# A graph layer with routed FFN on one core: reordering the opening, and moving the router's sum of products one step ahead

## Chip, cores and metric

One Trainium2 chip, one core. The metric is the device time of one execution in microseconds. The median of three runs before the change is 588.78 us (588.38 to 588.81).

## The reference, cut to what matters

x has 8 batches of 1024 nodes by 128 features, adj 8 masks of 1024 by 1024.

```
xn  = layernorm(x)
h   = relu(bn1(conv1x1(xn)));  x_conv = relu(bn2(conv17(h)) + xn)
s   = xn @ w_se.T + b_se                       # 3 coordinates a node
A   = exp(-dist(s, s)) * adj;  x_nmp = A @ relu(xn @ w_msg.T + b_msg)
gru = GRU cell(input = [x_conv, x_nmp], state = xn)
x1  = x + gru
w   = layernorm(x1) @ wr + br                  # router weight of each node
y   = FFN (gelu, 128-512-128) of the 511 nodes with the largest w, times w, put at their rows
out = x1 + (y + layernorm(x1))
```

All of it is float32. BN parameters and biases are inputs, so scale and shift are worked out in the kernel.

## The kernel before, in words

**Work and order.** Everything is unrolled and written by hand for five engines, which run their own streams and meet at semaphores: PE (TensorE), DVE (VectorE), ACT (ScalarE), POOL (GpSimd) and SP (SyncE, which only issues DMAs). A queue executes in the order written, so an instruction that waits holds all that stands behind it. The kernel loops over the batches b = 0 to 7. `step(b, q, first, last)` on ACT, DVE and POOL, and its counterpart on PE, does one batch: the convolution and the distance operands, then the adjacency of 16 steps u (eight node tiles t by two halves h), then the gates. What belongs to the batch before (candidate, blend, router) stands between. The selection of b-2 (ranking by counting, L1116 to L1123) and the scatter of the chosen rows (L570, one indirect DMA a tile, from POOL) run inside the adjacency of b.

**Precision.** A float32 matmul is done as three products of fp32r parts (`three`, L1343 to L1345): ACT writes the rounded hi part, DVE the remainder (lo). Weights are split in `PIECES`, each a pair of raw and split columns: `hi_of_weights` on ACT (L821), `lo_of_weights` on DVE (L978), each counted by wH_ok and wL_ok, which PE waits for. The order in which ACT takes them is HI_ORDER.

**The opening** (batch 0). DVE takes the moments (L918 to L938), POOL raises the variance to the power -0.5 (L480, `inv_std`), DVE normalises (L944), PE transposes (L1352), ACT copies out xT and xTH (L791, L792), DVE makes xTL (L989). PE runs the 1x1 convolution and the embedding (twelve products of 512 columns). DVE works out BN and gate parameters (`parameters`, L962 to L972). The convolution of 17 taps is split into even and odd phases, which need sums and pair sums of taps: S and SC are summed by DVE (L1150, L1152), WEC and WOC by POOL (L542, L544). The operands are differences of the ReLU output (L664, tile hab): DVE makes L997 and L998 with ACT's hi (L672, L682) and its own lo (L1003, L1007), POOL makes L597, L587 and L588. On PE, conv_common writes one group to a bank N (from SC, operand ZB) and then C (from S, operand ZEF1), conv_even and conv_odd follow, then the adjacency starts with `front(0, 0)`: a D matmul (L1459, distance operands U and V from DVE L1060) and four transposes of the mask (L1465).

**The adjacency.** In each step PE does D and M, and the products N (L1488) of the step three before; ACT takes the exponential (L770), DVE multiplies with the mask (L1092, `weigh`), which the transposes two steps later wait for. Small work is hung on steps: `conv_sum` and `conv_lo` of the convolution (L1075, L1079), statistics of batch b+2 (L918, L924), normalising b+1, and for the batch before `node_weights` (L1103, the sum of the router's products that POOL made at L523, and L1106, which writes the weights into R). PE spreads those weights to a bank with `row_of_weights` (L1441, eight transposes) behind step 14, in the last batch behind 13.

**Loads.** SP sends x(0), constants, the first weights, the taps, x(1), the gate weights (into the adjacency's tile, which is still free), then 3 MB of adjacency 0 and, once all weights are split (wL_ok 5), the 1 MB that lies where the gate weights were; then x(2), x(3) and seven blank rows.

```
PIECES = [(raw_w[:, 0:W_IH], wall[:, :, 0:W_IH]),
          (raw_t[:, taps(0, KO + KQ + 1)], wc2[:, :, taps(T_S, KO + KQ + 1)]),
          (raw_p[:, :], wc2[:, :, taps(T_WEC, 2 * KQ)]),
          (raw_t[:, taps(T_WE - T_S, 2 * KO)], wc2[:, :, taps(T_WE, 2 * KO)]),
          (raw_w[:, W_IH:], wall[:, :, W_IH:])]
```

Of the kernel before, what the change touches and what calls it, by code (L numbers as in the profile page):

```python
# [22 lines left out]
P = 128  # L23
# [29 lines left out]
LAG = 3  # L53
W_AT, W_LAST = 13, 12
# [88 lines left out]
def build(nc, x, adj, vectors, weights, conv2_w, const, out):  # L143
    ctx = ExitStack()
    with ctx:
# [23 lines left out]

        bmsg = col(V_MSG, D)  # L170
# [45 lines left out]
        raw_w = flat[:, 0:N_W]  # L216

        Xs = flat[:, 0:NXS * TH * ROW].rearrange("p (s c r) -> p s c r", s=NXS, c=TH)
        xflat = xall[:, :, :, :].rearrange("p s t d -> p (s t d)")
        g = [[xflat[:, j * HALF:(j + 1) * HALF] for j in range(HT)],  # L220
# [26 lines left out]
        N_PARAM = 10  # L247
        T0_FREE = N_W // N
# [17 lines left out]
        stats1, rstd_ok, xn_ok = sem("stats1"), sem("rstd_ok"), sem("xn_ok")  # L266
# [83 lines left out]
        def taps(at, n):  # L350
# [8 lines left out]
        W_FIRST, W_SUMS, W_PAIRS, W_TAPS, W_GATES = range(5)  # L359
        HI_ORDER = (W_FIRST, W_TAPS, W_SUMS, W_PAIRS, W_GATES)  # L360
# [38 lines left out]
        def _(sp):  # L399
# [11 lines left out]
            def load_adj0(t0, t1, pieces):  # L411

                if pieces:
                    sp.wait_ge(wL_ok, pieces)
                sp.dma_start(adjb[:, t0:t1, :], adj_v[0][:, t0:t1]).then_inc(adj0_in, 16)
# [26 lines left out]
            load_adj0(T0_FREE, T, 0)  # L442
            load_adj0(0, T0_FREE, W_GATES + 1)
            for b in range(2, NX):
                load_x(b)
            sp.wait_ge(blank_ok, 2)
            for b in range(NXS):
                sp.dma_start(sel[b][HALF - 1:HALF, :], blank[:, :]).then_inc(blank_out, 16)
            for b in range(B):
                if b > 0:  # L450
                    store_base(b - 1)
                    if b + NX - 1 < B:
                        load_x(b + NX - 1)
                if b < B - 1:
                    load_adj(b + 1)
# [18 lines left out]
        def _(pool):  # L474
# [3 lines left out]
            def inv_std(b):  # L478
                wait(pool, agg, b, 1, 1)
                nc.gpsimd.tensor_tensor(rstd[:, :], ve[:, :], col(V_EXP, T), ALU.pow).then_inc(rstd_ok, 1)  # L480
# [49 lines left out]
            inv_std(0)  # L530
# [3 lines left out]
            pool.wait_ge(vec_in, 16)  # L534

            for n, (vv, tt) in enumerate(((V_V1, V_T1), (V_V2, V_T2))):
                nc.gpsimd.tensor_scalar(col(tt), col(vv), EPS, None, ALU.add).then_inc(prep_pool, 1)
                pool.wait_ge(prep_pool, 2 + 2 * n)
                nc.gpsimd.tensor_tensor(col(tt), col(tt), col(V_EXP), ALU.pow).then_inc(prep_pool, 1)
            pool.wait_ge(c2_in, 16)  # L540
            pool.wait_ge(xTL_ok, NH)
            nc.gpsimd.tensor_tensor(raw_p[:, 0:KQ * D], RAW_E[:, 0:KQ * D], RAW_E[:, KQ * D:],  # L542
                                    ALU.add).then_inc(pair_w, 1)
            nc.gpsimd.tensor_tensor(raw_p[:, KQ * D:], RAW_O[:, 0:KQ * D], RAW_O[:, KQ * D:],  # L544
                                    ALU.add).then_inc(pair_w, 1)

            def row_numbers(b, q):

                if b < 2:
                    pool.wait_ge(wL_ok, W_TAPS + 1)  # L550
# [106 lines left out]
        def _(act):  # L657
# [87 lines left out]
            def normalise2(b, q, ts):  # L745

                if ts[0] == 0:
                    wait(act, rstd2_ok, b, 1, 1)
                    wait(act, x1_ok, b, NH, NH)
                    if b == 0:  # L750
                        act.wait_ge(wL_ok, W_TAPS + 1)
# [10 lines left out]
            def exps(b):  # L762

                for u in range(NU):
# [10 lines left out]
                    if u == 4:  # L775
                        conv_hi(b, 0)
                    if u == 9:
# [48 lines left out]
            hi_of_weights(W_TAPS)  # L826
            act.wait_ge(sum_w, 2)
            hi_of_weights(W_SUMS)
# [821 lines left out]
```

## Time and profile before

| what | value |
|---|---|
| median of three runs | 588.78 us (588.38 to 588.81) |
| the profiled execution: its own time, its span | 590.15 us, 588.3 us |
| busy PE, DVE, ACT, POOL | 93%, 81%, 60%, 45% of the span |
| chain that ended last | PE 62%, DVE 22%, issue 6%, ACT 5%, another core or an unknown queue 3%, DMA 1% |
| granted TensorE clock, mean | 0.991 |
| DMA moved | 54.52 MB, mean 93 GB/s |

A span is the time from the first to the last record of the core; the execution's own time holds what lies around it. Starts are given in us from the span's start. A row of a timeline stands for one or several instructions of one line, and the brackets at its end tell how long the engine was idle before it and what ended that. The chain is followed back from the last instruction through what released each step.

### The profile page before, as it was taken

The numbers are of one execution on the slowest core, as the hardware profiler recorded it, in microseconds if no ns is written. First come the engines' busy times: TensorE is split into PE (matmuls) and PEld (weight loads), VectorE is DVE, ScalarE is ACT, GpSimd is POOL, SyncE is SP. The second block draws the span as 40 slices with busy tenths as digits, with TensorE's granted clock in tenths as the row PEclk, the third lists the DMA queues.
The fourth block names the chain that finished last, engine by engine and source line by source line (L and its number), as shares of the span: only waits on it lengthen the run. The fifth ranks groups of instructions, "written<-read, shape, count | busy, mean of one in ns | idle before, by whom it ended". The sixth has DMA issues, their size and how long they took to land.

```text
span 588.3 us, 9022 instructions
## 1 busy us (share of the span) xinstructions
PE 548.3 (93%) x2956; PEld 418.9 (71%) x2956; DVE 479.2 (81%) x1064; ACT 352.5 (60%) x613; POOL 265.3 (45%) x347
## 2 busy tenths in 40 slices
PE   2789999999999899998999899989998998899996
PEld 2686689678966797678767896779667965666663
DVE  5896469689996989889997989699959987988722
ACT  3655666866685477567574748556854773455552
POOL 3522243524367234824474445543642347337552
PEclk9899999999999989999999899999999999999999
DMA  8440610081008200550047001710063003602111
GB/s 290 166 145 2 237 49 2 13 299 48 1 10 280 105 2 1 160 234 1 1 105 289 1 2 45 259 55 1 8 231 122 1 0 109 208 14 80 33 40 58
DMA packets 33355, 54.52 MB, mean 93 GB/s; under 512 B 2114, under 2 KB 23067, under 8 KB 33182
## 3 DMA queue, kind: packets, MB, share of 16 engines
q1 hardware_dynamic: 29726, 48.42, 23.6%
q0 software_dynamic: 3584, 5.54, 2.7%
q8 instruction: 23, 0.38, 0.3%
q14 instruction: 22, 0.18, 0.1%
HBM read 44.21 MB, written 13.43 MB: 98 GB/s over the span
## 4 chain that ended last, share of the span: by engine, by line
PE 62%; DVE 22%; issue 6%; ACT 5%; another core or an unknown queue 3%; DMA 1%; POOL 0%; DVEq 0%; ACTq 0%; POOLq 0%
PE N L1488 15%; PE M L1465 9%; PE N L1586 5%; PE C L1343 5%; PE D L1459 5%; PE C L1344 5%; PE C L1345 5%; DVE junk L1122 4%; DVE junk L1116 3%; PE N L1343 2%; DVE junk L1123 2%; DVE ga L1026 2%; PE N L1344 2%; PE N L1345 2%
## 5 line engine op out<-in xcount | busy, mean ns | idle before, releaser
L770 ACT ACTIVATE tr<-D 128x512 f32<-128x512 f32 x128 | 76.2, 596 | 80.7 <-PE D L1459 74.5
L1459 PE MATMUL D<-V,U 128*128 128x512 f32 x128 | 89.3, 698 | 1.5 <-DMA adjb<-in_adj 1.5
L1465 PEld LDWEIGHTS M<-cst,adjb 128*128 128x128 f32 x512 | 63.9, 141 | 35.1 <-issue 22.0
L1465 PE MATMUL M<-cst,adjb 128*128 128x128 f32 x512 | 76.8, 273 | 0.2 <-DVE tz L1092 0.2
L570 POOL DMA_INDIRECT sel<-R,ridx x56 | 57.1, 1020 | 16.0 <-issue 15.6
L1488 PE MATMUL N<-ga,msgF 128*128 128x512 f32 x128 | 64.2, 594 | 0.0
L1488 PE MATMUL N<-tz,msgF 128*128 128x512 f32 x128 | 64.2, 594 | 0.0
L1343 PE MATMUL C<-zR,wc 128*128 128x256 f32 x208 | 61.2, 294 | 0.0
L1344 PE MATMUL C<-zR,wc 128*128 128x256 f32 x208 | 59.3, 285 | 0.0
L1345 PE MATMUL C<-zR,wc 128*128 128x256 f32 x208 | 59.1, 284 | 0.0
L514 POOL TENSOR_TENSOR ga<-xT,gn 128x512 f32<-128x512 f32 x16 | 21.3, 1332 | 79.3 <-ACT gn L815 79.1
L1092 DVE TENSOR_TENSOR ga<-tr,M 128x512 f32<-128x512 f32 x64 | 43.6, 681 | 15.9 <-ACT tr L770 9.7
L1122 DVE TENSOR_SCALAR_CACHE_REDUCE junk<-W,R 128x1024 bf16<-128x1024 f32 (+3 forms) x64 | 51.6, 807 | 4.2 <-ACT W L732 3.6
L1092 DVE TENSOR_TENSOR tz<-tr,M 128x512 f32<-128x512 f32 x64 | 43.6, 683 | 9.1 <-ACT tr L770 6.5
L616 POOL TENSOR_TENSOR wk<-tz,xT 128x512 f32<-128x512 f32 x8 | 12.5, 1560 | 72.5 <-DVE tz L1020 72.5
L1343 PE MATMUL N<-zR,wc 128*128 128x256 f32 x112 | 34.2, 305 | 11.6 <-DVE zR L1003 11.1
L1459 PEld LDWEIGHTS D<-V,U 128*128 128x128 f32 x128 | 24.3, 190 | 24.6 <-ACT tr L770 18.1
L1116 DVE TENSOR_SCALAR_CACHE_REDUCE junk<-W,R 128x128 bf16<-128x128 f32 (+6 forms) x56 | 41.3, 738 | 0.0
L1344 PEld LDWEIGHTS C<-zR,wc 128*128 128x128 f32 x208 | 40.2, 193 | 0.0
L1343 PEld LDWEIGHTS C<-zR,wc 128*128 128x128 f32 x208 | 40.1, 193 | 0.0
L1345 PEld LDWEIGHTS C<-zR,wc 128*128 128x128 f32 x208 | 40.1, 193 | 0.0
L581 POOL DMA_INDIRECT out<-xn,adjb x28 | 28.4, 1013 | 20.7 <-DVE xn L1272 14.0
(238 smaller groups left out, 1514.8 us busy)
## 6 DMA issues: line engine op xcount, KB each, us to landing
adjb<-in_adj SPq DMA_DIRECT2D x7, 4096.0 KB, 14.2
adjb<-sel SPq DMA_DIRECT2D x7, 516.0 KB, 7.1
xall<-in_x SPq DMA_DIRECT2D x7, 512.0 KB
out<-R SPq DMA_DIRECT2D x7, 512.0 KB
adjb<-in_adj SPq DMA_DIRECT2D x1, 3072.0 KB, 16.7
R<-in_conv_w SPq DMA_DIRECT2D x1, 1088.0 KB, 7.9
adjb<-in_adj SPq DMA_DIRECT2D x1, 1024.0 KB, 5.0
sel<-R,ridx POOLq DMA_INDIRECT x56
```

Source lines behind the costliest of these rows:

```text
L570: nc.gpsimd.indirect_dma_start(sel[b], bass.IndirectOffsetOnAxis(ap=ridx[:, q, t:t + 1], axis=0), R[:, q, t, :], None, bounds_check=KEEP - ...
L770: nc.scalar.activation(E[:, u % NE, :], Db[u % NH][:, :], ACT.Exp, scale=-1.0).then_inc(exp_ok, 1)
L1092: TT(A[u % NA], E[:, u % NE, :], Mb[u % NH][:, :], ALU.mult).then_inc(A_ok, 1)
L1116: TS(junk[:, t % 2, 0:t * P], W[:, 0:t * P], R[:, q, t, R_W:R_W + 1], None, ALU.is_ge, ALU.add, accum_out=acc[:, 0, t:t + 1])
L1122: TS(junk[:, k, t * P:N], W[:, t * P:], w, None, ALU.is_gt, ALU.add, accum_out=acc[:, 1, t:t + 1])
L1343: MM(out_, wgt(0), hi, start=start, stop=False)
L1344: MM(out_, wgt(0), lo, start=False, stop=False)
L1345: return MM(out_, wgt(1), hi, start=False, stop=stop)
L1459: MM(Db[h][:, :], U[:, t * P:(t + 1) * P], V[:, half(h)], start=True, stop=True).then_inc(d_ps, 1)
L1465: i = TR(Mb[h][:, k * P:(k + 1) * P], adjb[:, h * TH + k, t * P:(t + 1) * P], ident)
L1488: MM(Nb[h][:, :], msgF[:, t, :], A[v % NA], start=t == 0, stop=t == T - 1).then_inc(nm_ps, 1)
L1586: i = MM(Nb[p][:, :], wf2[:, j, :], g[p][j], start=j == 0, stop=j == HT - 1)
```

## The change

It does two things.

**The opening.** PIECES becomes eight: S and SC apart, even (W_WE) and odd taps (W_WO) apart, the gate weights apart by input (W_IN) and state (W_STATE). The lo halves of SC and S come behind the first operands; those of the gates go into the first adjacency behind weigh 7 and 9 (ACT: behind exp 5 and 7), and so do the gate parameters (behind weigh 8). The BN parameters are computed for both norms at once and before lo xT. POOL raises the first variance in two halves, and makes its pair sums in the first step, behind its first difference. Raw gate weights lie in the slots of x(2) and x(3), so adjacency 0 is one DMA of 4 MB that waits for nothing, and x(2) and x(3) are loaded once all eight pieces are split. PE runs four matmuls on a zeroed tile ahead of all else.

**The router.** In batches 1 to 6 `node_weights` goes from step 12 to 11 (in the last from 11 to 10), and `conv_lo(b, 1)` from 11 to 12 in all.

```diff
-                  (raw_t[:, taps(0, KO + KQ + 1)], wc2[:, :, taps(T_S, KO + KQ + 1)]),
+                  (raw_t[:, taps(T_SC - T_S, KQ + 1)], wc2[:, :, taps(T_SC, KQ + 1)]),
+                  (raw_t[:, taps(0, KO)], wc2[:, :, taps(T_S, KO)]),
                   (raw_p[:, :], wc2[:, :, taps(T_WEC, 2 * KQ)]),
-                  (raw_t[:, taps(T_WE - T_S, 2 * KO)], wc2[:, :, taps(T_WE, 2 * KO)]),
-                  (raw_w[:, W_IH:], wall[:, :, W_IH:])]
+                  (raw_t[:, taps(T_WE - T_S, KO)], wc2[:, :, taps(T_WE, KO)]),
+                  (raw_t[:, taps(T_WO - T_S, KO)], wc2[:, :, taps(T_WO, KO)]),
+                  (raw_w[:, W_IH:W_HH], wall[:, :, W_IH:W_HH]),
+                  (raw_w[:, W_HH:], wall[:, :, W_HH:])]
+        HI_ORDER = (W_FIRST, W_WE, W_SC, W_S, W_PAIRS, W_WO, W_IN, W_STATE)
...
-            load_adj0(T0_FREE, T, 0)
-            load_adj0(0, T0_FREE, W_GATES + 1)
-            for b in range(2, NX):
-                load_x(b)
+            load_adj0()
             sp.wait_ge(blank_ok, 2)
...
+            sp.wait_ge(wL_ok, len(PIECES))
+            for b in range(2, NX):
+                load_x(b)
...
+            def inv_std0():
+                pool.wait_ge(agg, 1)
+                for h, done in ((0, rstd0_ok), (1, rstd_ok)):
+                    ts = slice(h * TH, (h + 1) * TH)
+                    nc.gpsimd.tensor_tensor(rstd[:, ts], ve[:, ts], col(V_EXP, TH), ALU.pow).then_inc(done, 1)
...
                 differences(b, 0)
+                if first:
+                    pairs_of_taps()
                 differences_of_e(b)
...
-            hi_of_weights(W_TAPS)
-            act.wait_ge(sum_w, 2)
-            hi_of_weights(W_SUMS)
-            act.wait_ge(prep_dve, N_PARAM)
+            hi_of_weights(W_WE)
+            act.wait_ge(prep_dve, N_PARAM_1)
...
                 hi_of_odd(b, 0, hab[:, 1, :], ab_ok, NH, NH)
                 if first:
+                    act.wait_ge(sum_w, 2)
+                    hi_of_weights(W_SC)
+                    hi_of_weights(W_S)
+                hi_of_pair(b, 0, EF1, 0)
+                if first:
                     act.wait_ge(pair_w, 2)
                     hi_of_weights(W_PAIRS)
...
+            parameters()
             lo_of_weights(W_FIRST)
             lo_of_xT(0, 0)
-            parameters()
...
-            lo_of_weights(W_SUMS)
...
                 lo_of_odd(b, 0, hab[:, 1, :], ZB)
+                if first:
+                    lo_of_weights(W_SC)
+                    lo_of_weights(W_S)
                 lo_of_pair(b, 0, EF1, ZEF1)
...
-                    if u == 11:
+                    if u == 12:
                         conv_lo(b, 1)
+                    if first and u == 8:
+                        gate_parameters()
+                    if first and u in (7, 9):
+                        lo_of_weights(W_IN if u == 7 else W_STATE)
...
-                    if not first and u == 12 - last:
+                    if not first and u == 11 - last:
                         node_weights(b - 1, 1 - q)
...
+            def warm_up():
+                pe.wait_ge(prep_dve, 1)
+                for _ in range(N_WARM):
+                    MM(N1[:, :], hab[:, 0, 0:P], hab[:, 1, 0:HALF], start=True, stop=True)
```

The rows of an engine's queue, before and now (line numbers of the changed file are 13 to 22 higher from the middle on). DVE in the opening, from the last parameter to the lo half of the even taps, before; vec holds parameters, R the raw taps, W the raw pair sums, wc the split ones, zR the operands:

```order
L972 TENSOR_SCALAR vec<-vec 128x1
L1150 TENSOR_TENSOR R<-R 128x1024
L1152 TENSOR_TENSOR R<-R 128x512
L978 TENSOR_TENSOR wc<-R,wc 128x1664
L997 TENSOR_TENSOR tr<-hab 128x260
L998 TENSOR_TENSOR tr<-hab 128x260
L1003 TENSOR_TENSOR zR<-hab,zR 128x260
L1007 TENSOR_TENSOR zR<-tr,zR 128x520
L978 TENSOR_TENSOR wc<-W,wc 128x1024
L1044 TENSOR_TENSOR msgF<-D,vec 128x512 x2
L1003 TENSOR_TENSOR zR<-junk,zR 128x260
L978 TENSOR_TENSOR wc<-R,wc 128x2048
```

and now, from the last BN parameter:

```order
L978 TENSOR_TENSOR vec<-vec 128x2
L991 TENSOR_TENSOR wall<-xall,wall 128x384
L1002 TENSOR_TENSOR xTL<-xT,xTH 128x512 x2
L1163 TENSOR_TENSOR R<-R 128x1024
L1165 TENSOR_TENSOR R<-R 128x512
L1010 TENSOR_TENSOR tr<-hab 128x260
L1011 TENSOR_TENSOR tr<-hab 128x260
L1016 TENSOR_TENSOR zR<-hab,zR 128x260
L991 TENSOR_TENSOR wc<-R,wc 128x640
L991 TENSOR_TENSOR wc<-R,wc 128x1024
L1020 TENSOR_TENSOR zR<-tr,zR 128x520
L991 TENSOR_TENSOR wc<-W,wc 128x1024
```

The 1664 lo columns ahead of the differences are gone, and 640 and 1024 stand behind the first lo operand (zR from hab).

POOL in the opening, from the power of the first variance, before (blank is a row of zeros, junk and xn hold differences):

```order
L480 TENSOR_TENSOR rstd<-ve,vec 128x8
L531 MEMSET blank 1x257
L532 IOTA blank 1x1
L537 TENSOR_SCALAR vec<-vec 128x1
L539 TENSOR_TENSOR vec<-vec 128x1
L537 TENSOR_SCALAR vec<-vec 128x1
L539 TENSOR_TENSOR vec<-vec 128x1
L542 TENSOR_TENSOR W<-R 128x512
L544 TENSOR_TENSOR W<-R 128x512
L597 TENSOR_TENSOR junk<-hab 128x521
L587 TENSOR_TENSOR xn<-junk 128x260
```

and now:

```order
L486 TENSOR_TENSOR rstd<-ve,vec 128x4 x2
L538 TENSOR_SCALAR vec<-vec 128x2
L540 TENSOR_TENSOR vec<-vec 128x2
L541 MEMSET blank 1x257
L542 IOTA blank 1x1
L602 TENSOR_TENSOR junk<-hab 128x521
L547 TENSOR_TENSOR W<-R 128x512
L549 TENSOR_TENSOR W<-R 128x512
L592 TENSOR_TENSOR xn<-junk 128x260
```

The two sums into W stood ahead of the first difference, and stand behind it now; the power is two instructions.

DVE in the adjacency of batch 2, steps 10 to 13, before (tz and ga from M are weigh, wv and R from wv are the router's weights, zR from wk is conv_lo, ridx are the indices of the chosen rows):

```order
L1092 TENSOR_TENSOR ga<-tr,M 128x512
L1079 SCALAR_TENSOR_TENSOR zR<-wk,zR 128x2x256
L1092 TENSOR_TENSOR tz<-tr,M 128x512
L1103 TENSOR_REDUCE wv<-hab 128x8
L1106 TENSOR_SCALAR R<-wv,vec 128x8
L1092 TENSOR_TENSOR tz<-tr,M 128x512
L1135 TENSOR_TENSOR acc<-acc 128x4
L1139 TENSOR_TENSOR ridx<-acc 128x4
L1092 TENSOR_TENSOR ga<-tr,M 128x512
```

and now:

```order
L1105 TENSOR_TENSOR ga<-tr,M 128x512
L1116 TENSOR_REDUCE wv<-hab 128x8
L1119 TENSOR_SCALAR R<-wv,vec 128x8
L1105 TENSOR_TENSOR tz<-tr,M 128x512
L1092 SCALAR_TENSOR_TENSOR zR<-wk,zR 128x2x256
L1105 TENSOR_TENSOR tz<-tr,M 128x512
L1148 TENSOR_TENSOR acc<-acc 128x4
L1152 TENSOR_TENSOR ridx<-acc 128x4
L1105 TENSOR_TENSOR ga<-tr,M 128x512
```

The sum and the write of the weights went ahead of the third weigh of these rows, conv_lo behind it.

## Rows read from the trace of the kernel before

**Rows 1.** Windows: us, busy PE, PEld, DVE, ACT, POOL (x), PEclk, DMA share, GB/s.
```profile
18.20:20.60 2.40, 0.00 (x0) 0.00 (x0) 0.74 (x2) 2.20 (x3) 0.00 (x0) 1.00 0.94 375
20.60:24.80 4.20, 3.27 (x16) 3.00 (x16) 4.20 (x5) 2.96 (x6) 3.32 (x4) 0.59 0.06 22
44.00:66.00 22.00, 22.00 (x104) 13.85 (x103) 14.10 (x27) 13.41 (x25) 5.03 (x18) 1.00 0.08 19
```

**Rows 2.** Timeline, DVE, opening: start, us, line, operation [idle before <-releaser].
```profile
12.74 0.69 DVE L989 TENSOR_TENSOR xTL<-xT,xTH 128x512 fp32r<-128x512 f32 x1 [0.29 <-ACT xTH L792]
...
16.43 1.21 DVE L1150 TENSOR_TENSOR R<-R 128x1024 f32<-128x1024 f32 x1
...
21.83 1.33 DVE L997 TENSOR_TENSOR tr<-hab 128x260 f32<-128x260 f32 x1
...
36.28 0.74 DVE L1060 SCALAR_TENSOR_TENSOR V<-xTL,cst,V 128x512 fp32r<-128x512 f32 x1
```

**Rows 3.** Timeline, PE, opening: C group of conv_common, and the first D.
```profile
26.69 0.28 PE L1343 MATMUL C<-zR,wc 128*128 128x256 f32 x1
...
38.56 0.50 PE L1459 MATMUL D<-V,U 128*128 128x512 f32 x1 [1.46 <-DMA adjb<-in_adj]
```

**Rows 4.** Timeline, POOL, opening.
```profile
6.47 1.67 POOL L480 TENSOR_TENSOR rstd<-ve,vec 128x8 f32<-128x8 f32 x1 [5.65 <-DVE ve L938]
...
8.90 0.59 POOL L539 TENSOR_TENSOR vec<-vec 128x1 f32<-128x1 f32 x1
...
14.82 1.27 POOL L544 TENSOR_TENSOR W<-R 128x512 f32<-128x512 f32 x1
```

**Rows 5.** Timeline, ACT, opening.
```profile
12.53 1.91 ACT L821 ACTIVATE wc<-R 128x2048 fp32r<-128x2048 f32 x1
18.40 1.59 ACT L821 ACTIVATE wc<-R 128x1664 fp32r<-128x1664 f32 x1 [3.96 <-DVE R L1152]
19.90 1.43 ACT L664 ACTIVATE hab<-D,vec 128x512 f32<-128x512 f32 x2
```

**Rows 6.** Timeline, DVE, batch 1: the first operand difference.
```profile
82.18 0.43 DVE L997 TENSOR_TENSOR tr<-hab 128x260 f32<-128x260 f32 x1 [1.46 <-ACT hab L664]
```

**Rows 7.** DMA issues: KB each, us to landing.
```profile
adjb<-in_adj SPq DMA_DIRECT2D x1, 3072.0 KB, 16.7
```

**Rows 8.** Timeline, PE, steps 14 of batches 2 and 6, 13 of batch 7.
```profile
178.08 0.60 PE L1465 MATMUL M<-cst,adjb 128*128 128x128 f32 x4
179.23 1.06 PE L1441 MATMUL C<-cst,R 128*128 128x128 f32 x8 [0.55 <-DVE R L1106]
...
429.24 1.06 PE L1441 MATMUL C<-cst,R 128*128 128x128 f32 x8 [0.42 <-issue]
...
491.37 0.84 PE L1441 MATMUL C<-cst,R 128*128 128x128 f32 x6 [1.58 <-DVE R L1106]
```

**Rows 9.** Timeline, DVE, steps 11 to 13 of batch 2.
```profile
175.75 1.10 DVE L1079 SCALAR_TENSOR_TENSOR zR<-wk,zR 128x512 fp32r<-128x512 f32 x1
176.75 0.68 DVE L1092 TENSOR_TENSOR tz<-tr,M 128x512 f32<-128x512 f32 x1
177.35 1.22 DVE L1103 TENSOR_REDUCE wv<-hab 128x8 f32<-128x1024 f32 x1
178.60 0.48 DVE L1106 TENSOR_SCALAR R<-wv,vec 128x8 f32<-128x8 f32 x1
178.74 0.68 DVE L1092 TENSOR_TENSOR tz<-tr,M 128x512 f32<-128x512 f32 x1
```

**Rows 10.** Timeline, ACT: copy of the next xT in batches 1 and 2.
```profile
124.27 0.60 ACT L791 ACTIVATE xT<-D 128x512 f32<-128x512 f32 x1 [0.75 <-PE D L1352]
...
186.70 0.60 ACT L791 ACTIVATE xT<-D 128x512 f32<-128x512 f32 x1 [3.45 <-remote]
```

**Rows 11.** Waits of the whole span: us in total, times, longest us.
```profile
ACT xT L791 <- remote: 17.5, 5, 3.6
```

**Rows 12.** Timeline, POOL, batch 2: the eighth scatter of selected rows.
```profile
184.50 0.97 POOL L570 DMA_INDIRECT sel<-R,ridx  x1 [0.31 <-issue]
```

More of the change, by code:

```diff
@@ L53 @@
 LAG = 3
+N_WARM = 4
 W_AT, W_LAST = 13, 12
@@ L409, in load_adj, with load_adj0 @@
                 sp.dma_start(adjb[:, :, :], adj_v[b]).then_inc(adj_in, 16)
[L411 to L415, printed above, removed]
+            def load_adj0():
+                sp.dma_start(adjb[:, :, :], adj_v[0]).then_inc(adj0_in, 16)
             def store_base(b):
@@ L528, in inv_std2 @@
                 nc.gpsimd.tensor_tensor(rstd2[:, B - 1, :], ve[:, :], col(V_EXP, T), ALU.pow).then_inc(rstd2_ok, 1)
-            inv_std(0)
+            inv_std0()
+            pool.wait_ge(vec_in, 16)
+            nc.gpsimd.tensor_scalar(col(V_T1, 2), both(V_V1), EPS, None, ALU.add).then_inc(prep_pool, 1)
+            pool.wait_ge(prep_pool, 2)
+            nc.gpsimd.tensor_tensor(col(V_T1, 2), col(V_T1, 2), col(V_EXP, 2), ALU.pow).then_inc(prep_pool, 1)
             nc.gpsimd.memset(blank[:, 0:R_AT], 0.0).then_inc(blank_ok, 1)
@@ L533, in _, with pairs_of_taps @@
                            channel_multiplier=0).then_inc(blank_ok, 1)
[L534 to L545, printed above, removed]
+            def pairs_of_taps():
+                pool.wait_ge(c2_in, 16)
+                nc.gpsimd.tensor_tensor(raw_p[:, 0:KQ * D], RAW_E[:, 0:KQ * D], RAW_E[:, KQ * D:],
+                                        ALU.add).then_inc(pair_w, 1)
+                nc.gpsimd.tensor_tensor(raw_p[:, KQ * D:], RAW_O[:, 0:KQ * D], RAW_O[:, KQ * D:],
+                                        ALU.add).then_inc(pair_w, 1)
             def row_numbers(b, q):
                 if b < 2:
-                    pool.wait_ge(wL_ok, W_TAPS + 1)
+                    pool.wait_ge(wL_ok, W_WO + 1)
                 for s_, v in scattered(q, b):
@@ L776, in exps @@
                         conv_hi(b, 0)
+                    if b == 0 and u in (5, 7):
+                        act.wait_ge(w2_in, 16)
+                        hi_of_weights(W_IN if u == 5 else W_STATE)
                     if u == 9:
@@ L834, in step @@
                 if first:
+                    act.wait_ge(sum_w, 2)
[3 more added lines that the diff above has]
+                if first:
                     act.wait_ge(pair_w, 2)
                     hi_of_weights(W_PAIRS)
-                hi_of_pair(b, 0, EF1, 0)
-                if not first:
+                else:
                     candidate(b - 1, 1)
@@ L960, in parameters, with gate_parameters @@
                 dve.wait_ge(vec_in, 16)
[L961 to L968 removed]
+                dve.wait_ge(prep_pool, 3)
+                small(TT(col(V_SC1, 2), both(V_G1), col(V_T1, 2), ALU.mult))
+                small(TT(col(V_T1, 2), both(V_M1), col(V_SC1, 2), ALU.mult))
+                small(TT(col(V_SH1, 2), both(V_B1), col(V_T1, 2), ALU.subtract), False)
+                assert n_dve == N_PARAM_1
+            def gate_parameters():
                 small(TT(col(V_GB, 2), col(V_BIH, 2), col(V_BHH, 2), ALU.add))
@@ L1159, in step @@
                 lo_of_odd(b, 0, hab[:, 1, :], ZB)
+                if first:
+                    lo_of_weights(W_SC)
+                    lo_of_weights(W_S)
                 lo_of_pair(b, 0, EF1, ZEF1)
@@ L1412, in conv_odd @@
             def conv_odd(b):
+                if b == 0:
+                    pe.wait_ge(wL_ok, W_WO + 1)
                 wait(pe, zL_ok, b, NZ, ZF)
```

44 lines of the change are left out of this document (19 added, 25 removed).

## Prediction

> **What bounds the kernel now.** I read the page first, for the share of each engine, then the windows by stage, then the timelines of the opening engine by engine, and last the place in every batch where TensorE (PE) fetches the router's weights. In the steady part PE is the bound: in the first adjacency it is busy all 22.00 us of 22.00, VectorE (DVE) only 14.10 and ScalarE (ACT) 13.41 [rows 1]. The opening is different. The reader is to see there that PE stands idle or half clocked (granted 0.59 from 20.6 to 24.8 us [rows 1]) while a serial path runs over DVE, ACT and DVE: the parameters, the sums of taps, the hi part of the sums, the lo part, and only then the first convolution operand at 21.83 [rows 2]. The opening ends with the first D matmul at 38.56, after 1.46 us of waiting for the adjacency's DMA [rows 3], whose last MB SP sends only when the gate weights are split. So time can be won before 38.56, and after it only where PE stands idle: one such place per batch is the router, six times.
>
> A measurement of this kernel can tell about 0.2%, 1.2 us, from no change. The profiled execution took 590.15 us, 1.37 above the median of the runs, 588.78; I take differences from its rows and set them against the median.
>
> **The opening, part by part.**
>
> *Power in halves.* GpSimd (POOL) takes 1.67 us for 8 columns and 0.59 for one [rows 4]. Four columns lie between; in a straight line 1.05. So normalising starts 0.62 sooner (bounds: 0 if a half costs as much as the whole, 1.08 if as little as one column), and the transposes, the copies of xT and the second lo half at 12.74 [rows 2] with it: that one ends at about 12.7 instead of 13.35.
>
> *Parameters.* Nine small DVE instructions become three there, ahead of lo xT, where DVE waits for ACT anyway. From 13.35 to the sums at 16.43 [rows 2] the nine took 3.08 us, POOL's pair sums beside them [rows 4]; that is off the path. The three gate instructions go into the first adjacency, where DVE has 7.9 us free in 22.
>
> *Sums.* They stay: 16.43 to 18.40, where ACT takes over [rows 2, 5], with 0.1 of handing over; now about 12.7 to 14.5.
>
> *Hi weights.* ACT did 2048 columns in 1.91 at 12.53, then waited 3.96 for the sums, then 1664 in 1.59, then ReLU in 1.43 [rows 5]. Now it does 1024 (1.0 by the same rate), starting some 0.6 sooner, and goes straight to ReLU: that ends at 12.0 + 1.0 + 1.4 = 14.4 instead of 21.33. So the operand differences can start at 14.5 instead of 21.83.
>
> *Pair sums moved.* Here something comes back. POOL's first difference (521 columns) and the two pair sums (512, 1.27 each [rows 4]; I take 1.2 for each of the three, net of DVE's share) now stand against DVE's L997, L998 and L1003. L997 took 1.33 with POOL beside it [rows 2] and 0.43 without, in the second batch [rows 6]: the two engines take turns, each for a whole instruction. The Trainium skill says so too (SBUF — State Buffer, Who interferes with whom): a DVE instruction with two SBUF inputs and a GpSimd instruction that reads SBUF exclude each other until the one that began is through. That rule speaks against this part of the change, since the pair sums ran beside one-column work before and now stand between operands. So I count turns: 14.5 + 1.2 + 0.35 + 1.2 + 0.35 + 1.2 + 0.35 = 19.15 for ZB, the lo operand of conv_common. If nothing were excluded DVE would be there at 15.6: 3.6 is the most this part can give back.
>
> *Lo weights.* The 1664 columns are no longer ahead of the operands; 640 and 1024 come behind ZB, at 1.15 net for 1024 (the sum of taps, as long and of the same operands, shows 1.21 [rows 2]) and 0.7 for 640. conv_common's N group can start at 19.15 + 0.35 (a POOL turn) + 0.7 = 20.2; with 1.15, another turn and L1007's 0.7, its C group at 20.2 + 1.15 + 0.35 + 0.7 = 22.4. It started at 26.69 [rows 3]: 4.2 to 4.3 sooner.
>
> *From there PE paces itself.* From C's start to the first D PE took 38.56 - 26.69 = 11.87, 1.46 of it the adjacency's wait. The weights behind it shrink on DVE too (2048 to 1024 columns, 1664 to 1024: 1.6 less), so V, which ended at 37.02 [rows 2], is ready 4.2 + 1.6 = 5.8 sooner at 31.2, ahead of PE. The first D then stands at 22.4 + 11.87 - 1.46 = 32.8, unless it still waits for the adjacency. That is now one transfer of 4 MB at the place of the 3 MB one, which landed 16.7 after its issue [rows 7] at about 6; another MB at the rate of these 3 would add 5.6, so at worst 28.3. It is hidden, and the wait of 1.46 goes. **Opening: 38.56 - 32.8 = 5.8 us**, bounds 2.8 (the clock, below: 3 less) and 9.4 (no turns: 3.6 more).
>
> *What is moved into the first adjacency.* ACT gets 0.75 and 0.87, DVE 0.87, three small ones and 1.0: 1.6 and about 2.3 us in a stage where they have 8.6 and 7.9 free and PE paces [rows 1]. Each piece goes behind one weigh, in steps of their own. Cost 0; without that cover at most 2.3. The loads of x(2) and x(3) now wait for the last weight piece (about 47) and are read some 9 us later by the statistics of batch 2, with DMA idle: 0. The seven blank rows move ahead of them: 0. The four warm-up matmuls run before xn exists: 0, or 0.9 late for the transposes if they run at the lower clock.
>
> **The router, every batch.** PE's fetch of the weights (L1441) starts at 179.23, 0.55 after the transposes beside it, since R is late; 0.42 in batch 6, 1.58 in the last [rows 8]. The gap that a batch without the wait shows is 0.17 shorter still, so the stall is about 0.6 to 0.7 in each of batches 2 to 6 (five, sum 3.1) and 1.75 in the last; batch 1 has none. The change puts the sum of products (1.22) and R ahead of weigh(12), and lo of the convolution (1.10 [rows 9]) behind it. R is ready at 175.75 + 1.22 + 0.48 = 177.45, before PE asks, so the stall goes. weigh(12) ends at about 177.8 instead of 177.43 (175.75 + 1.25 + 0.14 + 0.68, by the starts of these rows [rows 9]), against the transposes that need it at 178.08 [rows 8]: 0.2 to spare. In the last batch weigh(11) is 1.4 late, the transposes lose 1.0, the fetch wins 1.75: **0.7 won**.
>
> *But is it kept in batches 2 to 6?* Behind it ACT's copy of the next xT stands still: in batch 1 it comes at 124.27 after 0.75, in batch 2 at 186.70 after 3.45 for something that the profile cannot name [rows 10], and so in five batches, 17.5 us in all [rows 11]. The copy heads the chain to the next batch's gates. It starts 2.2 us after POOL's eighth scatter of selected rows (184.50 [rows 12]; 2.20 to 2.32 in the five), and as regularly 7.5 us after L1441. Batch 1, without scatters, has no such wait. POOL's train is not moved by the change; if it sets the copy, PE wins 0.6 and waits 0.6 longer. I take that: **0 in batches 2 to 6**, bound 3.1.
>
> Sum: 5.8 + 0.7 + 0 = 6.5, so 588.78 - 6.5 = **582.3 us**.
>
> **Rivals.**
>
> *Kept.* The copy hangs on PE's progress, not on POOL. For: the offset to L1441 is as steady (0.12 us of scatter) as the one to POOL. Against: batch 1 runs the same PE sequence without the wait. Then 582.3 - 3.1 = 579.2. Chance 0.28.
>
> *Low clock eats it.* PE is now idle from the messages (about 18) to 20.2, as it was from 18.2 to 20.6, ahead of the stretch granted 0.59 [rows 1]. If the lower level (1.2 instead of 2.4 GHz) holds in conv_common, its 15 matmuls of N and up to half of the 27 of C cost 0.12 more each: 1.8 to 3. That gives 584.1 to 585.3. Against: the warm-up begins earlier and idle gaps are shorter. The Trainium skill (TensorE: Matmul & The Clock Gate) states that the lower rate is the default and activity releases it, which the granted 0.59 after an idle stretch agrees with. Chance 0.12.
>
> *Slower: weigh(12) misses its transposes.* It has 0.2 to spare at 178.08. If the sum of products is held up, PE stalls in every step 14, and what follows is late by it. From 1.1 a batch in six batches the whole gain is gone; at 1.5, with only 3 won in the opening, 588.8 - 3 + 6 x 1.5 = 594.8. For: the rows of DVE there follow each other without idle time [rows 9]. Against: the sum's 1.22 was measured with POOL's scatters already running. Chance 0.05 with all that stays above 590.
>
> *The moved pieces do nothing.* If the path at 21.83 were set by something the timelines don't show and only the adjacency's wait went, 588.78 - 1.5 - 0.7 = 586.6. Against: each wait on it is named. Chance 0.05.
>
> My forecast has the remaining 0.50. Faster by over 0.2% (under 587.6): 0.88 with the tails; within: 0.06; slower: 0.06. The range takes in "kept" and the low clock: 578.8 to 585.5.
>
> **What would show it.** Right: parameters of 0.15 right behind xn; ReLU by 14.5; L997 to L1003 and the pair sums in turns to about 19; conv_common's C group at 22.4; first D at 32.8 with no wait for the adjacency; PE busy throughout the first adjacency; L1441 without idle in batches 2 to 6, and the idle before the copy of xT 0.6 longer. Wrong: that last idle unchanged (kept); granted clock under 1 behind 20 us; idle ahead of step 14's transposes.

## Result and the profile after

The changed kernel takes **566.05 us** (median of 8 runs, 565.29 to 566.45) against 588.96 for the kernel before in the same comparison: ratio 0.9607, 95% interval 0.9596 to 0.9618. That is 22.9 us won; 6.5 were predicted, with a range that ended at 578.8. The profiled span fell from 588.3 to 564.6 us.

Where the 23.7 us of span lie is read from the start of the first D matmul of each batch. The first moved from 38.56 [rows 3] to 32.86: 5.70. From there to the first D of batch 2 both take the same (117.2 and 117.3). The five batches 2 to 6, from first D to first D, took 63.20, 61.85, 63.15, 61.94 and 61.86 before and 58.97, 58.96, 58.94, 59.00 and 58.97 now: 17.16. Batch 7 with the FFN behind it: 0.9. So three quarters of the gain lie where the prediction had put 0.

**The opening.** PE in the changed kernel (a timeline, as in [rows 3]): the first product of conv_common's N group, of its C group, and the first D.

```profile
20.18 0.39 PE L1361 MATMUL N<-zR,wc 128*128 128x256 f32 x1 [2.21 <-DVE wc L991]
...
22.86 0.36 PE L1361 MATMUL C<-zR,wc 128*128 128x256 f32 x1 [0.62 <-DVE zR L1020]
...
32.86 0.47 PE L1481 MATMUL D<-V,U 128*128 128x512 f32 x1
```

The reader is to see 20.18, 22.86 and 32.86 where the prediction has 20.2, 22.4 and 32.8, and that the first D has no wait for the adjacency in its brackets. DVE there, the rows that answer to [rows 2]: sums, the two first differences, the first lo, the two lo pieces of SC and S, and V.

```profile
12.53 1.22 DVE L1163 TENSOR_TENSOR R<-R 128x1024 f32<-128x1024 f32 x1
...
15.23 0.43 DVE L1010 TENSOR_TENSOR tr<-hab 128x260 f32<-128x260 f32 x1 [0.76 <-ACT hab L671]
15.58 1.33 DVE L1011 TENSOR_TENSOR tr<-hab 128x260 f32<-128x260 f32 x1
16.83 1.49 DVE L1016 TENSOR_TENSOR zR<-hab,zR 128x260 fp32r<-128x260 f32 x1
18.25 3.44 DVE L991 TENSOR_TENSOR wc<-R,wc 128x640 fp32r<-128x640 f32 x2
...
31.97 0.74 DVE L1073 SCALAR_TENSOR_TENSOR V<-xTL,cst,V 128x512 fp32r<-128x512 f32 x1
```

POOL, the rows that answer to [rows 4] behind the power: the first difference, the two pair sums, and the first of the next pair.

```profile
15.28 1.35 POOL L602 TENSOR_TENSOR junk<-hab 128x521 f32<-128x521 f32 x1 [5.26 <-ACT hab L671]
16.58 1.46 POOL L547 TENSOR_TENSOR W<-R 128x512 f32<-128x512 f32 x1
18.00 1.45 POOL L549 TENSOR_TENSOR W<-R 128x512 f32<-128x512 f32 x1
19.41 1.20 POOL L592 TENSOR_TENSOR xn<-junk 128x260 f32<-128x260 f32 x1
```

DVE's 15.58, 16.83 and 18.25 last 1.33, 1.49 and 3.44 us (two pieces) where 0.43, 0.43 and about 1.85 would do alone. The first two end some 0.3 us behind a POOL instruction that ran beside them (16.91 behind 16.63, 18.32 behind 18.04): the turns that were counted. Windows of the same stretch (columns as in [rows 1]):

```profile
12.00:16.00 4.00, 4.00 (x12) 3.06 (x11) 3.21 (x5) 3.10 (x5) 0.72 (x1) 0.60 1.02 411
...
20.00:22.00 2.00, 1.82 (x15) 1.82 (x15) 2.00 (x3) 1.95 (x4) 2.00 (x2) 1.00 1.02 410
```

Here the 1x1 convolution ran at the lower level in spite of the warm-up (0.60 from 12 to 16), and conv_common, behind 2.2 us without any matmul, at the full one. This differs from execution to execution: in the profiles of experiments 1 and 8, whose opening is the same, the 1x1 convolution ran at the full level (1.00 from 12 to 16) and conv_common at the lower one (0.50 from 20 to 22). The first D stood at 32.09 and 31.93 there.

**The router.** PE in batch 2 and in the last batch, the rows that answer to [rows 8]:

```profile
172.46 0.60 PE L1487 MATMUL M<-cst,adjb 128*128 128x128 f32 x4
172.89 1.04 PE L1463 MATMUL C<-cst,R 128*128 128x128 f32 x8
...
467.57 0.66 PE L1487 MATMUL M<-cst,adjb 128*128 128x128 f32 x4 [0.91 <-DVE ga L1105]
468.07 1.04 PE L1463 MATMUL C<-cst,R 128*128 128x128 f32 x8
```

The fetch of the weights (L1463) follows its transposes after 0.43 with no idle time. In the last batch the transposes wait 0.91 for weigh(11), as forecast.

**ACT's copy of the next xT**, the row that answers to 186.70 in [rows 10], and the line of the waits that stands in place of [rows 11]:

```profile
177.65 0.60 ACT L801 ACTIVATE xT<-D 128x512 f32<-128x512 f32 x1 [0.75 <-PE D L1370]
```
```profile
ACT xT L801 <- PE D L1370: 7.5, 8, 1.8
```

The 17.5 us of waiting for something unnamed are gone; the copy comes 0.75 after ACT is free, released by PE, as in batch 1 before. So the copy was late by 2.7 to 2.8 us in each of the five batches. What that costs shows where PE begins the convolution of the next batch: it stands idle there for 1.99 us in batch 2 before (first row), and for 0.20 now (second row).

```profile
205.41 0.40 PE L1343 MATMUL N<-zR,wc 128*128 128x256 f32 x1 [1.99 <-DVE zR L1003]
197.06 0.39 PE L1361 MATMUL N<-zR,wc 128*128 128x256 f32 x1 [0.20 <-DVE zR L1016]
```

Behind that idle time the granted clock fell to the lower level in two of the five batches before (0.57 from 205.5 to 209.5, 0.66 from 331.0 to 336.0); they are the two that took over 63 us, 1.2 to 1.4 more than the others. In the changed kernel it fell in none. The late copy is the difference that matters, and the experiments are about it.

**What else moved there.** POOL's third and fourth scatter of batch 2, and DVE's lo of the convolution, now in step 12:

```profile
172.46 1.60 POOL L575 DMA_INDIRECT sel<-R,ridx  x1 [0.30 <-issue]
174.37 0.97 POOL L575 DMA_INDIRECT sel<-R,ridx  x1 [0.30 <-DVE ridx L1152]
```
```profile
172.11 1.10 DVE L1092 SCALAR_TENSOR_TENSOR zR<-wk,zR 128x512 fp32r<-128x512 f32 x1
```

The third scatter began 0.35 after lo of the convolution (two inputs in SBUF) and took 1.60 instead of 0.97. The fourth starts 1.91 after it, where 1.28 is the rhythm ([rows 12] and its neighbours). Before, this DVE instruction ran at 175.75 [rows 9], when the first scatter was already under way; the second began in its last 0.04 us and took 0.99, so no scatter was held up.

### The profile page after: what moved, and what is told of

The parts are those of the page before. It is cut to its first block and busy times, and to the rows that moved or that the text cites. A ratio compares the mean times of both kernels' runs of the same rounds, so it can differ in the third digit from the quotient of the medians.

```text
span 564.6 us, 9042 instructions
## 1 busy us (share of the span) xinstructions
PE 544.6 (96%) x2964; PEld 415.8 (74%) x2964; DVE 481.8 (85%) x1064; ACT 354.5 (63%) x616; POOL 275.7 (49%) x346
## 5 line engine op out<-in xcount | busy, mean ns | idle before, releaser
L575 POOL DMA_INDIRECT sel<-R,ridx x56 | 61.2, 1093 | 16.0 <-issue 13.8
L1361 PE MATMUL C<-zR,wc 128*128 128x256 f32 x208 | 60.5, 291 | 0.6 <-DVE zR L1020 0.6
L1362 PE MATMUL C<-zR,wc 128*128 128x256 f32 x208 | 58.6, 282 | 0.0
L1363 PE MATMUL C<-zR,wc 128*128 128x256 f32 x208 | 58.5, 281 | 0.0
L520 POOL TENSOR_TENSOR ga<-xT,gn 128x512 f32<-128x512 f32 x16 | 22.8, 1425 | 45.0 <-ACT gn L825 44.2
L602 POOL TENSOR_TENSOR junk<-hab 128x521 f32<-128x521 f32 x16 | 20.2, 1260 | 42.2 <-ACT hab L671 42.2
L1361 PEld LDWEIGHTS C<-zR,wc 128*128 128x128 f32 x208 | 39.2, 189 | 0.8 <-issue 0.8
L1362 PEld LDWEIGHTS C<-zR,wc 128*128 128x128 f32 x208 | 39.3, 189 | 0.0
L1363 PEld LDWEIGHTS C<-zR,wc 128*128 128x128 f32 x208 | 39.3, 189 | 0.0
```

The costliest lines, as they stand in the source:

```text
L575: nc.gpsimd.indirect_dma_start(sel[b], bass.IndirectOffsetOnAxis(ap=ridx[:, q, t:t + 1], axis=0), R[:, q, t, :], None, bounds_check=KEEP - ...
L1361: MM(out_, wgt(0), hi, start=start, stop=False)
L1362: MM(out_, wgt(0), lo, start=False, stop=False)
L1363: return MM(out_, wgt(1), hi, start=False, stop=stop)
```

## Experiments

Times are medians, each with its ratio to the kernel before on the same chip. "Late copy" is ACT's copy of the next xT waiting over 0.75 us in batches 2 to 6. The theories first were: A, the late copy follows from PE's own wait for the router's weights; B, it went because the opening shifted the program; C, the place of lo of the convolution alone decides.

**1. Opening alone** (the changed kernel with the two steps of the router back):

```diff
-                    if u == 12:
+                    if u == 11:
                         conv_lo(b, 1)
...
-                    if not first and u == 11 - last:
+                    if not first and u == 12 - last:
                         node_weights(b - 1, 1 - q)
```

> The changed kernel with the router's sum of products back in step 12 and lo of the convolution back in step 11: the opening alone. Theory A (ACT's late copy of xT in batches 2 to 6 follows from PE's own wait for the router's weights, and went because that wait went): only the opening's 5.7 us are won, 583.2 us against 588.9, and the copy waits some 3.5 us in five batches as before. Theory B (the shift of the whole program by the opening, or the new loads, took the wait away): about 566, no such wait.

582.41 us (580.53 to 584.57) against 588.23, ratio 0.9906 [0.9866, 0.9945]: 5.8 won. From the waits:

```profile
ACT xT L801 <- remote: 16.8, 5, 3.6
```

B falls: the late copy is as before.

**2. Router alone** (the two lines of the first diff the other way round, in the kernel before).

> The kernel before with only the two moves in steps 11 and 12. Theory A: 566.05 + 5.7 = 571.8 us, PE's fetch of the weights without idle, the copy of xT after 0.75 us of waiting for PE in all batches. Theory B: 588 to 589, the waits of 3.5 us stay.

572.66 us (571.96 to 572.72), ratio 0.9741 [0.9693, 0.9789]: 15.6 won, no late copy. The two parts add up: 5.8 + 15.6 = 21.4 of 22.9.

**3. Lo of the convolution in step 12, the sum of products staying there behind it:**

```diff
-                    if u == 11:
+                    if u == 12:
                         conv_lo(b, 1)
```

> The kernel before with lo of the convolution in step 12, ahead of the sum of products, which stays in step 12: R comes no earlier, at most a little later. Theory A: PE still waits at the fetch (0.5 us or more), the copy still waits, 588 to 592 us. Theory C (the place of lo of the convolution alone takes the wait away): 572 us.

578.05 us (577.74 to 578.41), ratio 0.9839 [0.9791, 0.9887]: 10 won, though PE waits for R six times (waits), and the copy is late by 0.5 us at most:

```profile
PE C L1441 <- DVE R L1106: 2.6, 6, 0.6
```

A predicted 588 or more: it falls. The wait for R costs its own 0.6 and brings no late copy. In batch 3 lo of the convolution and two scatters stand so:

```profile
237.09 1.10 DVE L1079 SCALAR_TENSOR_TENSOR zR<-wk,zR 128x512 fp32r<-128x512 f32 x1
```
```profile
237.25 1.78 POOL L570 DMA_INDIRECT sel<-R,ridx  x1 [0.30 <-issue]
239.34 0.97 POOL L570 DMA_INDIRECT sel<-R,ridx  x1 [0.30 <-issue]
```

Here the second scatter begins inside it, takes 1.78, and the next starts 2.09 later. So the break comes one scatter sooner than in the changed kernel, and six follow it. The second half of the copy, which in the changed kernel follows the first without idle time, is still late in batches 2 to 5 (batch 3):

```profile
246.43 0.60 ACT L791 ACTIVATE xT<-D 128x512 f32<-128x512 f32 x1 [0.36 <-remote]
```

Batches 2 to 5 take 60.1 us instead of the changed kernel's 58.97. In batch 3 PE waits 0.4 us for R and 0.7 ahead of conv_common, where it waits 0.2 in the changed kernel. Over the batches this is most of the 6 us between 578 and C's 572, so C, as it stood, falls as well.

**4. PE's fetch one step later**, DVE and POOL untouched:

```diff
-W_AT, W_LAST = 13, 12
+W_AT, W_LAST = 14, 12
...
+                    if b > 0 and u == NU - 1 and w0 == NU - 1:
+                        row_of_weights(b - 1, 1, Cb[1])
```

> The kernel before with PE's fetch of the weights one step later (behind step 15 instead of 14; the last batch as it was), DVE as before: R is there when PE asks. Theory A: no idle at the fetch, the copy of xT without its wait of 3.5 us, about 572 to 574 us. If the wait hangs on DVE's or POOL's order instead and not on PE's wait for R, it stays: 586 to 589.

588.91 us (586.67 to 591.52), ratio 1.0009 [0.9983, 1.0034]. PE no longer waits for R in batches 2 to 6 (once, 1.2 us, in the last batch), and the late copy stays:

```profile
ACT xT L793 <- remote: 14.7, 6, 3.7
```

A is refuted from the other side: without the wait for R, nothing is won. A new theory, P: what decides is whether POOL's eight scatters follow each other without a break.

**5. A break between the third and the fourth scatter**, the kernel before otherwise:

```diff
                 for t in range(h * TH, (h + 1) * TH):
+                    if t == 3:
+                        pool.wait_ge(blank_out, 16 * NXS)
+                        for _ in range(3):
+                            pool.wait_ge(paused, n_paused[0])
+                            nc.gpsimd.memset(blank[:, 0:R_AT], 0.0).then_inc(paused, 1)
+                            n_paused[0] += 1
                     nc.gpsimd.indirect_dma_start(
```

> The kernel before with three small memsets (about 0.9 us with their semaphores) on POOL between the third and the fourth scatter of selected rows; DVE, ACT, PE as before. In the three runs without ACT's late copy that place (or the one before) has a gap of 0.77 us, since lo of the convolution holds a scatter up. Theory P (the late copy hangs on the rhythm of POOL's scatters: eight without a break): the wait of 3.5 us goes, PE's wait for R stays: 573 to 578 us. Theory L (it hangs on DVE's order, lo of the convolution before the sum): the wait stays, 588 to 589.

**576.36 us** (576.15 to 576.64), ratio 0.9752 [0.9733, 0.9770]: 14.5 us won by three memsets that do no work. POOL and ACT in batch 2:

```profile
178.42 0.98 POOL L577 DMA_INDIRECT sel<-R,ridx  x1 [0.30 <-issue]
179.38 1.03 POOL L575 MEMSET blank<- 1x257 f32 x3
180.84 0.97 POOL L577 DMA_INDIRECT sel<-R,ridx  x1 [0.43 <-issue]
```
```profile
184.32 0.60 ACT L798 ACTIVATE xT<-D 128x512 f32<-128x512 f32 x1 [0.75 <-PE D L1359]
```

The gap of 1.44 from the end of the third to the fourth is there, and the copy is released by PE after 0.75. L falls, P stands.

**6. The same break ahead of the first scatter** (`if t == 0`).

> The same memsets ahead of the first scatter: the eight are 0.9 us later and still without a break. Theory P in the form 'no break': the wait stays, 588 to 590. Theory P in the form 'what counts is where the scatters stand against PE's transposes': it goes or changes, 573 to 580. Theory L: stays, 588.

583.66 us (581.03 to 585.29), ratio 0.9883 [0.9860, 0.9906]: in between. In the profiled run the copy is late in three of five batches, by 1.3 to 2.0 us. So the place of the scatters against PE's transposes counts too: here six had begun when the transposes end, where seven had before. But the place alone does not decide. In batch 3 here (first fence) the sixth scatter begins just ahead of the transposes, and the copy is late; in batch 2 of the changed kernel (second fence) it does so as well, and the copy is on time (177.65 above). Here it is the sixth in a row, there the third behind the break.

```profile
243.01 0.97 POOL L577 DMA_INDIRECT sel<-R,ridx  x1 [0.30 <-issue]
243.17 1.04 PE L1359 MATMUL D<-cst,xn 128*128 128x128 f32 x8
245.07 0.60 ACT L798 ACTIVATE xT<-D 128x512 f32<-128x512 f32 x1 [2.01 <-PE D L1359]
```
```profile
176.92 0.97 POOL L575 DMA_INDIRECT sel<-R,ridx  x1 [0.30 <-issue]
177.01 1.04 PE L1370 MATMUL D<-cst,xn 128*128 128x128 f32 x8
```

**7. The next adjacency loaded after the copy:**

```diff
                 sp.wait_ge(k_ps, NU * b)
+                sp.wait_ge(xTH_ok, NH * (b + 1))
                 sp.dma_start(adjb[:, :, :], adj_v[b]).then_inc(adj_in, 16)
```

> The kernel before with SP's load of the next adjacency held until ACT has copied the next xT (some 5 us later; it still lands well before it is needed). Theory M (the late copy comes from the load of 4 MB starting among the scatters): the wait goes, 573 to 576 us. Theories P and L: it stays, 588 to 590.

591.24 us (590.80 to 592.79), ratio 1.0007 [0.9995, 1.0019]. M falls: the load plays no part.

**8. The changed kernel without lo of the convolution's second half** (from batch 1 on, so its low part is stale):

```diff
                     if u == 12:
-                        conv_lo(b, 1)
+                        if first:
+                            conv_lo(b, 1)
+                        else:
+                            wait(dve, xcH_ok, b, 2, 2)
+                            TS(col(V_T1), col(V_SC1), 1.0, None, ALU.mult).then_inc(xcL_ok, 1)
```

> The changed kernel in which lo of the convolution's second half is made in batch 0 only and a one-column instruction stands in its place afterwards (that low part is then stale): no DVE instruction interrupts the scatters. Theory P: the late copy comes back in batches 2 to 6 although PE does not wait for R: 575 to 583 us. Theory L: 560 to 566, no late copy.

585.08 us (583.84 to 587.07), ratio 0.9909 [0.9880, 0.9938]: with less work, some 18 us slower than the changed kernel by the ratios (0.9909 against 0.9607), and above the 583 that P allowed. POOL's third, fourth and eighth scatter of batch 3, and ACT's copy there:

```profile
232.48 0.97 POOL L575 DMA_INDIRECT sel<-R,ridx  x1 [0.30 <-issue]
233.75 0.97 POOL L575 DMA_INDIRECT sel<-R,ridx  x1 [0.30 <-issue]
...
238.88 0.97 POOL L575 DMA_INDIRECT sel<-R,ridx  x1 [0.30 <-issue]
```
```profile
241.46 0.60 ACT L801 ACTIVATE xT<-D 128x512 f32<-128x512 f32 x1 [4.39 <-remote]
```

The rhythm of 1.28 is unbroken, and the copy is late again, by more than in any batch before. DVE waits for PE too here. In batch 4 `weigh` starts 3.6 us behind PE's transposes of the mask, whose semaphore is raised at 301.27:

```profile
297.15 0.60 PE L1491 MATMUL M<-cst,adjb 128*128 128x128 f32 x4
```
```profile
301.35 0.69 DVE L1105 TENSOR_TENSOR ga<-tr,M 128x512 f32<-128x512 f32 x1 [3.52 <-issue]
```

This is the sharpest test: the instruction that the change moved wins time by being in POOL's way.

**9. A short break** (one memset in place of three; the fourth scatter 0.15 later than the rhythm).

> As the pause in the train, with one memset instead of three (a gap of some 0.4 us between the third and the fourth scatter). If any break resets the rhythm: 576 us as with three. If the break must be long (the scatters must fall behind PE's transposes or drain): the wait stays in part, 580 to 589.

582.66 us (580.83 to 584.38), ratio 0.9903 [0.9866, 0.9939]: late by 0 to 2.8 us, differently from batch to batch.

**10. The long break between the sixth and the seventh** (`if t == 6`).

> The three memsets between the sixth and the seventh scatter. If what counts is that no more than four or five scatters follow without a break: the wait comes after six and stays, 584 to 590. If it is enough that the seventh and eighth come after PE's transposes: the wait goes, 574 to 578.

577.11 us (576.87 to 577.41), ratio 0.9811 [0.9787, 0.9835]; no late copy. POOL in batch 2:

```profile
182.12 0.97 POOL L577 DMA_INDIRECT sel<-R,ridx  x1 [0.30 <-issue]
183.08 1.03 POOL L575 MEMSET blank<- 1x257 f32 x3
184.54 0.97 POOL L577 DMA_INDIRECT sel<-R,ridx  x1 [0.43 <-issue]
```

Six without a break did no harm when the seventh was kept back until PE's transposes were through; a limit of four or five is out. (In experiment 6 the sixth in a row was still under way when the transposes came; here it was through.)

**11. No warm-up** (`N_WARM = 0` in the changed kernel).

> The changed kernel without the four warm-up matmuls. The prediction counted them at 0. In the changed kernel's profile the products of the 1x1 convolution run at the lower clock anyway up to 15 us (granted 0.60 from 12 to 16), so 566 us, 0.3 more or less; if the warm-up is what brings the full rate at 15 us, the messages come 1.3 later, not on the path: still 566. If the clock then falls low in conv_common: 567 to 569.

567.55 us (566.97 to 568.57), ratio 0.9646 [0.9622, 0.9670]. By the ratios the warm-up is worth 2.3 us, and the intervals do not meet; against experiment 12, which has it, 1.2 by medians whose ranges meet. In the profiles the first D stands at 33.38 instead of 32.86, but with the same opening it lies anywhere from 31.93 to 32.86 (the changed kernel, experiments 1, 8, 13 and 14). So the warm-up seems to be worth something; how much is not shown.

**12. Pair sums ahead of the first difference** in the changed kernel.

```diff
                 differences(b, 0)
-                if first:
-                    pairs_of_taps()
                 differences_of_e(b)
...
+            pairs_of_taps()
```

> The changed kernel with POOL's pair sums back ahead of the first difference (waiting for the taps only, so at about 11.4 us). If taking turns with DVE is what the prediction counted (1.2 us each): conv_common's N group starts 1 to 2.4 us sooner than at 20.18, while the sums of taps get 1.2 to 2.4 longer: the end is 564.5 to 566.5. If there are no turns, nothing changes: 566.

566.40 us (565.51 to 567.57), ratio 0.9631 [0.9603, 0.9659]; N at 20.34, first D at 32.48. The two lo halves of xT, which POOL's sums now meet, take 3.44 us together instead of 0.69 each. The N group came no sooner, where 1 to 2.4 us were expected: the turns are taken elsewhere and cost about the same.

**13 and 14. The FFN's only run of eight.** In both kernels one GELU of ACT waits 2.6 us for something unnamed. In the changed kernel it stands right behind the only eight scatters into the output that follow each other without a break (later groups are of four). POOL's first and eighth of them, and ACT:

```profile
509.97 1.92 POOL L586 DMA_INDIRECT out<-xn,adjb  x1 [1.82 <-DVE xn L1290]
...
519.85 0.97 POOL L586 DMA_INDIRECT out<-xn,adjb  x1 [0.30 <-issue]
```
```profile
522.14 0.69 ACT L887 ACTIVATE xall<-C,vec 128x512 f32<-128x512 f32 x1 [2.58 <-remote]
```

Three memsets were put between the fourth and the fifth (13), and between the sixth and the seventh (14):

```diff
                 for c in range(TH):
+                    if (b, c) == (1, 0):
+                        for k in range(3):
...
+                            nc.gpsimd.memset(blank[:, 0:R_AT], 0.0).then_inc(paused, 1)
```

> The changed kernel with the three memsets between the fourth and the fifth of the eight scatters into the output that follow each other without a break in the FFN (both kernels have the only late signal left, 2.6 us ahead of one GELU, behind just these eight, and none behind the later groups of four). If an unbroken run of scatters is the cause in general: that wait of 2.6 us goes. PE has work in hand there (no idle time over 0.3 us), so the time falls by 0 to 2.6 us: 563.5 to 566. If the late copy was something of the adjacency: the wait stays, 566.

> The same break between the sixth and the seventh of these eight. As the break at that place sufficed in the adjacency (577 us like the one after the third), the wait of 2.6 us goes here too; if the run before a signal may hold at most four scatters, it stays.

The wait falls from 2.58 us to 1.00 and 0.99 in the two profiles, and PE is named as what ends it. POOL and the same GELU in 13:

```profile
514.02 0.97 POOL L594 DMA_INDIRECT out<-xn,adjb  x1 [0.30 <-issue]
514.98 1.03 POOL L591 MEMSET blank<- 1x257 f32 x3
516.45 0.97 POOL L594 DMA_INDIRECT out<-xn,adjb  x1 [0.44 <-issue]
```
```profile
519.81 0.69 ACT L895 ACTIVATE xall<-C,vec 128x512 f32<-128x512 f32 x1 [1.00 <-PE C L1371]
```

The time of 13 is 565.47 us (565.04 to 566.28), ratio 0.9584 [0.9553, 0.9616], of 14 566.27 in one run: against the changed kernel's 0.9607 [0.9596, 0.9618] not to be told apart, since PE had work in hand at that place.

## Why the prediction was right and wrong

*The opening: right, to the last tenth by luck.* 5.70 us in the profile and 5.8 alone (3.2 to 7.9 by its interval) against 5.8 forecast. Some terms were off and offset each other: ReLU ended at 15.2, not 14.4, since the 1x1 convolution ran at the lower level; the sums began 0.2 sooner; L1010 took no turn (0.43), but the lo pieces of SC and S took 3.44 instead of 1.85, as POOL's short differences took turns with them. The C group came 0.46 later than forecast, and PE took 10.00 us from there to the first D instead of 10.41; V ended at 32.71, not 31.2, only 0.15 ahead of it. The rival of a low clock did not come in this profile; in those of experiments 1 and 8 the lower level did hold in conv_common, and the first D was no later, since the 1x1 convolution had run at the full one. Its price was too high: in experiment 1 these matmuls start every 0.21 us at the lower level and every 0.12 at the full one, 0.09 more each and not 0.12 (and 15 with half of 27 at 0.12 come to 3.4, not 3). The exclusion that the Trainium skill states (SBUF — State Buffer, Who interferes with whom) held in these rows (1.33 us with a POOL instruction beside it, 0.43 without) and in experiment 12.

*Moved pieces at 0: right*; from the first D to that of batch 2 the kernels differ by 0.1 us. *The warm-up at 0* was probably too low, by a size that experiment 11 leaves open.

*The router's stall: right in mechanism.* The fetch no longer waits (0.43 behind its transposes). weigh(12) kept its transposes; in the last batch weigh(11) cost 0.91 where 1.0 was expected. The slower rival did not come.

*The step that failed: "POOL's train is not moved by the change; if it sets the copy, PE wins 0.6 and waits 0.6 longer ... 0 in batches 2 to 6, bound 3.1".* What follows the "if" was right: the copy does hang on POOL's scatters (experiments 5, 8, 10), and with the train unbroken PE wins nothing by not waiting for R (experiment 4), so the rival "kept" had the wrong cause. But the train was moved. Lo of the convolution went from 175.75 [rows 9], where the first scatter already ran, to a place where a scatter begins 0.2 to 0.35 us into it. That scatter is held up, which breaks the rhythm, and with the break the late copy goes: its idle time fell from 3.45 to 0.75 where 0.6 more was forecast. The five batches won 17.2 us, not 0, and not 3.1 either. About 3.2 of it are PE's own wait for R, which is kept once the copy is on time (a batch takes 59.6 us in experiment 5 and 59.0 in experiment 2); the other 14 are the late copy, with the lower clock behind it in two batches. The bound was too narrow because it counted only PE's 0.6 and took the 17.5 us of waiting [rows 11] as given, though the text itself named what set them. The same exclusion that was priced in the opening should have been asked of the DVE instruction moved in step 11: which POOL instruction does it now stand beside?

*Shown and not shown.* Shown: an unbroken run makes the copy late, and a break of 1 us behind its third or its sixth scatter, even a useless one, cures it. The lateness goes with the number of scatters since the last break. When PE's first signal for the copy fell due, the third since the break was under way in the changed kernel and in experiment 5 (the copy on time in all five batches), the fifth in experiment 3 (late by 0.5 in four of five), the sixth in experiment 6 (by 0 to 2.0), and the seventh in the kernel before and experiment 8 (by 2.1 to 3.6).

In batch 2 before, PE's transposes for the copy (first row) end at 184.41, and ACT starts it at 186.70. A signal from ACT to DVE during the same scatter (183.22 to 184.19) arrives at once: ACT ends at 183.26, and DVE starts at 183.48 (second row).

```profile
183.37 1.04 PE L1352 MATMUL D<-cst,xn 128*128 128x128 f32 x8
183.48 1.28 DVE L1122 TENSOR_SCALAR_CACHE_REDUCE junk<-W,R 128x1024 bf16<-128x1024 f32 x1 [0.75 <-ACT W L732]
```

The trace also records when each semaphore is raised. The two for these transposes are raised at 186.68 and 186.74, and those of PE's next products at 186.78 and 186.83, in a burst; in batch 1 each of the two comes 0.01 us behind its four transposes. In the same stretch semaphores of DVE (185.05) and POOL (186.04) are raised within 0.02 us of the ends of their instructions. PE's own instructions start at their usual pace meanwhile. So it is PE's signals that come late, by the records, whether ACT waits for them or DVE (experiment 8). Why scatters issued by POOL should delay them is not settled: not through the load of the adjacency (7), not through PE's wait (4), and not through lo of the convolution as such, which ran in full in experiments 5 and 10 at its old place.

## What to carry to other kernels

A wait that the profile cannot name, of the same length in batch after batch, is a price that can fall as a whole: look for what else runs at its start and its end, and bound the gain by the wait itself, not by the edit's own term. When an instruction moves, ask for each engine that shares something with it which instruction it now meets, since being in the way can also help. Where POOL issues many indirect DMAs in a row, try a break in the run ahead of the moment at which another engine's signal is due; in this kernel a microsecond of useless memsets was worth 14.

## What the runs showed of the hardware

- A run of eight indirect scatters (0.97 us each, one every 1.28) without a break made a signal of PE 2 to 4 us late when it was due while the seventh was under way (2.7 in batch 2 before; 2.1 to 3.6 in experiment 8), and by 0 to 2.0 when it was due during the sixth (experiment 6). When the next scatter came 1.1 us later than the rhythm, behind the third or the sixth, the signal was on time (experiments 5 and 10), as it was with 0.6 to 0.8 in the changed kernel; with 0.15 it was late by 0 to 2.8 (experiment 9). In the FFN, with scatters into another tensor, a signal was 1.6 late behind eight and on time with a break.
- A scatter that began 0.16 to 0.35 us into a DVE instruction with two SBUF inputs took 1.60 (changed kernel) and 1.78 us (experiment 3) instead of 0.97: it ended some 0.85 us behind that instruction in both.
